# Block products of a two-layer graph network: contraction tile outside, four accumulation banks at a time

## The chip, the core and the metric

The program runs on one core of a Trainium2 chip. The core has a matrix engine (TensorE; PE in the profile, with its weight loads as PEld), VectorE (DVE), ScalarE (ACT), GpSimd (POOL), and SyncE (SP), which here only issues transfers (DMAs). The metric is the device time of one execution in microseconds. Three runs of the kernel before took 1319.18, 1322.54 and 1323.46 us; the median is 1322.54.

## The reference

Eight batches of a graph with 2048 nodes and 128 features, and one 2048 x 2048 adjacency matrix for both layers, with values above zero only on its edges.

```python
h = jnp.maximum(_layernorm(x, axis=-1), 0.0)
x = x + _L0_gnn_ref(h, adj, adj, L0_gnn_Theta1, L0_gnn_bias)
h = jnp.maximum(_layernorm(x, axis=-1), 0.0)
x = x + _L1_gnn_ref(h, adj, L1_gnn_w, L1_gnn_a_src, L1_gnn_a_dst)
# layer 0: hops x1 = A'x0, x2 = 2 A'x1 - x0, taken twice with the same A;
#          out = relu([x0, x1, x2, x1, x2] @ Theta1 + bias)
# layer 1: h = x @ w; e[i, j] = leaky_relu(h[i].a_src + h[j].a_dst), only where a > 0;
#          out = softmax_j(e) @ h
```

Since both adjacency arguments are the same matrix, layer 0 is Z0 + A'(Z1 + A'Z2) with three projections Z0, Z1, Z2 of the normalised input: two hops, each one product of the 2048 x 2048 matrix with a 2048 x 1024 one.

## The kernel before

**Products.** The batches are split in two halves of four, so a row of 128 nodes is a tile of 128 x 512 (four batches by 128 features). Each hop is a product of 2 x 2 blocks, done with seven block products instead of eight, which takes sums of adjacency blocks and sums of factor blocks: 14 products in all, 0 to 6 for the first hop and 7 to 13 for the second. A block product has 8 output tiles `m` and 8 contraction tiles `k`. For precision each operand is split in a high and a low part, and three matmuls (high by high, high by low, low by high) are added up.

**Chunks and slots.** The adjacency block comes in 16 *chunks* of 128 x 512, 224 for the 14 products. A chunk is fetched by SyncE (`load_chunk`), for some products added to a second chunk on GpSimd (`make_sum`, products 2, 3, 5 and 6, whose sums are also stored for later products by `store_sum`), split by ScalarE (`high`) and VectorE (`low`), and used by TensorE (`chunk`, 12 matmuls). Four buffers rotate in each step. All engines run through the same numbered *slots*, one to a chunk, each engine with its own order of steps within a slot; tables and small functions (`project_slot`, `parts_slot`, `turn_slot`, `closing_slot`, `c_slot`) say in which slot a step stands. Nothing else orders the work: each engine runs its list in order and waits on semaphores.

Before the change a chunk is one output tile by four contraction tiles: chunk 2m and 2m + 1 make output tile `m`, in one of two accumulation banks (`acc`). The whole factor (eight `k`) is needed in the first two chunks of a product and until its last. Its halves stand in a ring of 12 tiles (`RING`), so that four of the next product's tiles are made early and the other four at the end of the product.

**Jobs.** A projection job (`JOBS`, 32 of them) takes one tile of x: statistics on VectorE, normalisation on ScalarE, four transposes and twelve matmuls on TensorE, each recorded as two rows (`transposes`, `project_a`). Its three results go to Z2, which stays on chip (`keep_z2`), and to Z1 and Z0 in one staging buffer, which GpSimd's queue stores to memory (`store_z`). Eight jobs stand ahead of chunk 0, eight more in every second chunk of product 0, the rest in every chunk after that. When a result block of a hop is complete, `close` on GpSimd adds Z1 or Z0, loaded again by `load_z`. In the second hop 32 further jobs follow the closes: `residual` with statistics, normalisation, transposes, `project_c`, and stores of x1 and of g, the input of layer 1.

**Masks.** GpSimd compares 64 adjacency chunks with zero (`make_mask`), SyncE has each turned by a transposing DMA (`turn_mask`) and stored (`store_mask`); layer 1 reads the turned mask as `mt`.

**Layer 1.** Eight batches; for each, VectorE makes 16 weight tiles of 128 x 2048 (`weights`, line 932), and TensorE uses each for 16 matmuls (line 1137). Factors of a batch come from the maximum over all nodes (`own`, `reduce_max` on GpSimd, `clip`, `factor`, `scale`). The first batch starts after the last chunk, with the last four jobs between its weight tiles.

Of the kernel before, what the change touches and what calls it, by code (L numbers as in the profile page):

```python
# [23 lines left out]
F32 = mybir.dt.float32  # L24
F32R = mybir.dt.float32r
# [41 lines left out]
CHUNKS = 2 * TILES  # L67
PRODUCTS = 14
# [6 lines left out]
MASKS = {0: 0, 1: 1, 2: 2, 4: 3}  # L75
MASK_BLOCK = ((0, 0), (0, 1), (1, 0), (1, 1))
# [5 lines left out]
RING = 12  # L82
# [9 lines left out]
def project_slot(j):  # L92

    return j - TILES if j < TILES else 2 * (j - TILES) if j < NT else j - 1
# [31 lines left out]
def turn_slot(n, k):  # L126

    return (n - 1) * CHUNKS + 2 * k + (2 if n == 2 else 1)
# [8 lines left out]
def layers(nc, wide, x, adj, theta, bias, gw, a_src, a_dst, z_dram, s_dram, mt_dram, x1_dram, g_dram, ds_dram, pad_dram, out):  # L137

    ctx = ExitStack()
    with ctx:  # L140
# [12 lines left out]
        with nc.sbuf_tensor("g1", [P, NT, GE], F32) as g1:  # L153
            pass
        sb("room", [P, TILES, W])
        with nc.sbuf_tensor("parts", [P, RING, 2, W], F32R) as parts:
            pass
        x1_t = sb("x1_t", [P, 2, NT, D])
# [8 lines left out]
        z_st = sb("z_st", [P, 2, W])  # L167
# [22 lines left out]
        acc = [ps[:, s, :] for s in range(2)]  # L190
        PS_T = (2, 0)
        PS_Z2 = (3, 1)
        PS_Z1 = (4, 6)
        PS_Z0 = (5, 7)
        PS_G = (6, 7)
# [4 lines left out]
        z_flat = z_st[:, :, :].rearrange("p a w -> p (a w)")  # L200
# [27 lines left out]
        z_out = [sem(f"z_out{hop}") for hop in range(2)]  # L228
# [13 lines left out]
        chunk_used = sem("chunk_used")  # L242
        turned = sem("turned")
# [43 lines left out]
        adj_v = adj.rearrange("(k p) (w c) -> w p k c", p=P, c=P)  # L287

        def adjacency(block, r):
            i, j = block  # L290
            k = TILES * j + KQ * (r % 2)
            return adj_v[TILES * i + r // 2, :, k:k + KQ, :]
# [8 lines left out]
        def ring(n, k):  # L301
            return (TILES * n + k) % RING

        def mask_place(c):
            n, r = divmod(c, CHUNKS)
            i, j = MASK_BLOCK[MASKS[n]]
            return TILES * i + r // 2, (TILES * j + KQ * (r % 2)) * P
# [15 lines left out]
        def _(sp):  # L323
            def load_x(j):
# [6 lines left out]
                else:  # L331
# [3 lines left out]
                    else:  # L335
                        sp.wait_ge(x1_out[s], (j - JOBS) // 4 * DMA)
                sp.dma_start(xt[:, s], x_v[half, t]).then_inc(x_in[s], DMA)

            def load_chunk(c):
# [3 lines left out]
                if c >= Q:  # L343
# [4 lines left out]
                    if before // CHUNKS in MASKS:  # L348
# [1026 lines left out]
```

## Time and profile before

| | |
|---|---|
| median of three runs | 1322.54 us |
| the profiled execution | 1320.02 us, span 1318.3 us, mean granted clock 0.987 |
| TensorE, matmul rows | 1245.1 us busy, 94% of the span |
| TensorE, weight loads | 1115.2 us, 85% |
| VectorE | 911.9 us, 69% |
| ScalarE | 466.4 us, 35% |
| GpSimd | 380.9 us, 29% |
| transfers | 220.08 MB, mean 167 GB/s |

The busy time of TensorE is the union of rows whose ends overlap, so that 94% is not 94% of its peak. The chain of waits on the page covers only the last 2.5 us of the program and says nothing on the products; how the span divides, and who waits for whom in each part, is read from the views by stage. A row says: start, duration, engine, line, operation, what it writes and reads, and in brackets how long its engine was idle before it and who ended that.

### The profile page before, as it was taken

How to read it: one execution, taken by the hardware profiler on the slowest of the kernel's cores; microseconds unless marked ns; L12 is line 12 of the kernel's file. 1: busy time of each engine (PE TensorE's matmuls, PEld its weight loads, DVE VectorE, ACT ScalarE, POOL GpSimd, SP SyncE). 2: the span in 40 equal slices, each digit the busy share in tenths (PEclk: the TensorE clock that was granted, in tenths of full speed). 3: DMA queues.
4: the chain of work that ended last, by engine and by line, in shares of the span. 5: the costliest groups of instructions: out<-in, count | busy, mean ns of one | idle time of the engine just before them, and what ended most of it. 6: DMA issues, size and time to landing. Idle time of an engine off the chain costs nothing. (4 is left out here: it accounts for less than half of the span.)

```text
span 1318.3 us, 21924 instructions
## 1 busy us (share of the span) xinstructions
PE 1245.1 (94%) x8069; PEld 1115.2 (85%) x8069; DVE 911.9 (69%) x1502; ACT 466.4 (35%) x1033; POOL 380.9 (29%) x380
## 2 busy tenths in 40 slices
PE   5899887979999999999999997899999999999997
PEld 5788776758878778888888876799999999999997
DVE  5646663758766654885689884868777777777773
ACT  6766563322322334563246664421011120101111
POOL 2554356765766630330023443310000000000000
PEclk9999999999989999999999999899999999999999
DMA  6699778898999963663357998432140403213011
GB/s 172 213 239 216 205 209 244 236 285 258 222 276 294 292 200 104 201 195 109 96 171 229 325 307 296 127 120 96 34 129 0 128 6 122 96 32 128 0 33 33
DMA packets 263619, 220.08 MB, mean 167 GB/s; under 512 B 46768, under 2 KB 221776, under 8 KB 262512
## 3 DMA queue, kind: packets, MB, share of 16 engines
q1 hardware_dynamic: 251264, 177.85, 47.2%
q0 software_dynamic: 12272, 41.18, 8.8%
q8 instruction: 45, 0.74, 0.2%
q14 instruction: 38, 0.31, 0.1%
HBM read 143.20 MB, written 67.39 MB: 160 GB/s over the span
## 5 line engine op out<-in xcount | busy, mean ns | idle before, releaser
L1137 PE MATMUL ps<-g,wt 128*128 128x129 f32 (+1 forms) x4096 | 462.9, 276 | 2.4 <-ACT scaled L778 1.3
L1137 PEld LDWEIGHTS ps<-g,wt 128*128 128x128 f32 x4096 | 460.7, 192 | 4.1 <-ACT scaled L778 1.5
L1122 PE MATMUL ps<-parts,a_hi 128*128 128x512 f32 x896 | 362.2, 404 | 16.4 <-DVE parts L803 11.8
L1124 PE MATMUL ps<-parts,a_lo 128*128 128x512 f32 x896 | 352.4, 393 | 0.0
L1123 PE MATMUL ps<-parts,a_hi 128*128 128x512 f32 x896 | 352.2, 393 | 0.0
L795 DVE TENSOR_TENSOR a_lo<-a_raw,a_hi 128x512 fp32r<-128x512 f32 x224 | 182.2, 814 | 186.2 <-ACT a_hi L613 184.8
L613 ACT ACTIVATE a_hi<-a_raw 128x512 fp32r<-128x512 f32 x224 | 140.7, 628 | 273.4 <-PE ps L1124 171.3
L1122 PEld LDWEIGHTS ps<-parts,a_hi 128*128 128x128 f32 x896 | 170.3, 190 | 56.0 <-DVE parts L803 15.4
L1124 PEld LDWEIGHTS ps<-parts,a_lo 128*128 128x128 f32 x896 | 169.9, 190 | 36.8
L1123 PEld LDWEIGHTS ps<-parts,a_hi 128*128 128x128 f32 x896 | 170.5, 190 | 32.2
L932 DVE SCALAR_TENSOR_TENSOR wt<-a_raw,rq,mt 128x2048 f32<-128x2048 f32 x64 | 149.2, 2349 | 39.8 <-PE ps L1137 39.8
L932 DVE SCALAR_TENSOR_TENSOR wt<-s_b,rq,mt 128x2048 f32<-128x2048 f32 x64 | 149.0, 2347 | 35.7 <-PE ps L1137 35.1
L525 POOL TENSOR_TENSOR blocks<-blocks,zin 128x512 f32<-128x512 f32 x64 | 85.8, 1341 | 289.0 <-DVE blocks L837 115.3
L634 ACT ACTIVATE h<-xt,nmr,rstd 128x128 f32<-128x128 f32 x256 | 105.5, 484 | 69.3 <-DVE nmr L872 69.0
L1080 PE MATMUL ps<-t_cat,ht 128*128 128x128 f32 x768 | 97.7, 287 | 19.5 <-DVE z_st L881 17.2
L1080 PEld LDWEIGHTS ps<-t_cat,ht 128*128 128x128 f32 x768 | 93.9, 201 | 24.8 <-issue 20.8
L515 POOL TENSOR_TENSOR a_raw<-a_raw,xt 128x512 f32<-128x512 f32 x64 | 89.9, 1404 | 60.5 <-DMA xt<-sum_scratch 41.6
L803 DVE TENSOR_TENSOR parts<-blocks,parts 128x512 fp32r<-128x512 f32 x112 | 90.1, 823 | 19.7 <-ACT parts L677 19.7
L778 ACT ACTIVATE scaled<-ps,rden 128x128 f32<-128x128 f32 x128 | 33.9, 415 | 196.8 <-DVE rden L954 196.8
L565 POOL DMA_DIRECT2D out<-x_t x7 | 8.4, 1200 | 303.7 <-DVE x_t L964 256.3
L508 POOL TENSOR_SCALAR mask<-a_raw 128x512 bf16<-128x512 f32 x48 | 75.5, 1574 | 29.7 <-DMA a_raw<-in_adj 29.1
L677 ACT ACTIVATE parts<-blocks 128x512 fp32r<-128x512 f32 x112 | 66.9, 620 | 1.4 <-DVE blocks L815 1.4
(85 smaller groups left out, 812.5 us busy)
## 6 DMA issues: line engine op xcount, KB each, us to landing
a_raw<-in_adj SPq DMA_DIRECT2D x160, 256.0 KB, 3.2
xt<-in_x SPq DMA_DIRECT2D x64, 256.0 KB, 3.4
z_scratch<-z_st POOLq DMA_DIRECT2D x64, 256.0 KB, 3.4
zin<-z_scratch SPq DMA_DIRECT2D x64, 256.0 KB, 4.0
sum_scratch<-a_raw SPq DMA_DIRECT2D x64, 256.0 KB, 4.4
a_raw<-sum_scratch SPq DMA_DIRECT2D x64, 256.0 KB, 3.1
g<-g_scratch SPq DMA_DIRECT2D x8, 1040.0 KB, 8.3
mask_scratch<-mask_t SPq DMA_DIRECT2D x64, 128.0 KB, 3.1
```

What stands on the lines that cost most here:

```text
L515: nc.gpsimd.tensor_tensor(a_raw[:, q, :], a_raw[:, q, :], second[:, q, :], ALU.add if n == 5 else ALU.subtract).then_inc(sum_ready, 1)
L525: nc.gpsimd.tensor_tensor(tile, tile, zin[:, s, :], ALU.add).then_inc(closed, 1)
L613: nc.scalar.activation(a_hi[:, q].rearrange("p k c -> p (k c)"), a_raw[:, q, :], ACT.Copy).then_inc(hi_ready, 1)
L634: done = nc.scalar.activation(h[:, j % 2, D * b:D * (b + 1)], xt[:, s, b, :], ACT.Relu, bias=nmr[:, s, b:b + 1], scale=rstd[:, s, b:b + 1])
L795: nc.vector.tensor_tensor(a_lo[:, q].rearrange("p k c -> p (k c)"), a_raw[:, q, :], a_hi[:, q].rearrange("p k c -> p (k c)").bitcast(F32), ...
L803: nc.vector.tensor_tensor(parts[:, slot, 1, :], factor_tile(n, k), parts[:, slot, 0, :].bitcast(F32), ALU.subtract).then_inc(part_ready, 1)
L932: nc.vector.scalar_tensor_tensor(wt[:, u, :], s_b[e], rq[:, e, 0, bass.ds(jj * NW + u, 1)], mt[:, jj * NW + u, :], ALU.max, ALU.mult).then ...
L1080: last = nc.tensor.matmul(ps[:, bank, D * b:D * (b + 1)], h_t, t_cat[:, m, :], start=True, stop=True)
L1122: nc.tensor.matmul(acc[m % 2], a_hi[:, q, kk, :], hi, start=k == 0, stop=False)
L1123: nc.tensor.matmul(acc[m % 2], a_hi[:, q, kk, :], lo, start=False, stop=False)
L1124: last = nc.tensor.matmul(acc[m % 2], a_lo[:, q, kk, :], hi, start=False, stop=k == TILES - 1)
L1137: last = nc.tensor.matmul(ps[:, t // PER, col:col + GC], wt[:, u, P * t:P * (t + 1)], g[e][:, jj * NW + u, 0:GC], start=opens, stop=True, ...
```

## The change

**What a chunk is.** A chunk becomes four output tiles by one contraction tile: 128 rows of the matrix by 512 columns in one piece of 2 KB a partition, where it was four pieces of 512 bytes. In a product, chunks 0 to 7 run over `k` for output tiles 0 to 3, chunks 8 to 15 for tiles 4 to 7. Four tiles accumulate at a time, each in a bank of its own: eight banks rotate in products 2 to 6, four in products 0 and 1, five from product 7 on. Four output tiles are complete in the last chunk of each half (`done_slot`), where their adds now stand together, and the closes follow one a slot. A factor tile is needed in one chunk of each half; tile `k` of the next product takes its place after chunk 8 + k.

**Jobs.** One job a slot from slot -2 on, with one set of four banks; the z staging buffer is doubled. Layer-1 jobs come two slots apart from the end of each half, so that the last ones stand in slots 224 to 238, in batch 0 of layer 1, which is written out in full. The reduction, clipping and scaling for batch 1 stand there as well, and `g1` has memory of its own.

**Masks.** The four mask blocks are made in products 0, 1, 4 and 10 instead of 0, 1, 2 and 4; in product 10 the chunk is loaded a second time for it, since the product itself reads a stored sum. A turned mask chunk is stored in 512 pieces of 256 bytes instead of 128 of 1 KB, one slot later than before.

```diff
-MASKS = {0: 0, 1: 1, 2: 2, 4: 3}
+MASKS = {0: 0, 1: 1, 4: 2, 10: 3}
+APART = 10
-    return j - TILES if j < TILES else 2 * (j - TILES) if j < NT else j - 1
+    return j - 2
+def done_slot(n, m):
+    return n * CHUNKS + TILES * (m // MT + 1)
-    return (7 * (group // 4) + CLOSING[group % 4]) * CHUNKS + 2 * m + 2
+    return done_slot(7 * (group // 4) + CLOSING[group % 4], m) + m % MT
-    return closing_slot(JOBS + v)
+    return closing_slot(JOBS + v) + v % MT
-        return k - TILES + 1
-    return (n - 1) * CHUNKS + (2 * k + 4 if k < TILES // 2 else 15 if k < 6 else 16)
+        return k - 1
+    return (n - 1) * CHUNKS + TILES + k + 1
+def acc_bank(n, m):
+    if n < 2:
+        return m % MT
+    if n < 7:
+        return (bank_turn(n, m) + MT) % 8
+    return bank_turn(n, m) % 5
...
-        adj_v = adj.rearrange("(k p) (w c) -> w p k c", p=P, c=P)
+        adj_v = adj.rearrange("(k p) (w c) -> k p w c", p=P, c=MT * P)
-            return adj_v[TILES * i + r // 2, :, k:k + KQ, :]
+            return adj_v[TILES * j + r % TILES, :, 2 * i + r // TILES, :]
...
-                sp.dma_start(mt_dram[w, :, column:column + KQ * P], mask_t[:, q, :]).then_inc(mask_out[q], DMA)
+                sp.dma_start(mt_dram[w:w + MT, :, column:column + P].rearrange("w c p -> c w p"),
+                             mask_t[:, q, :].rearrange("c (w p) -> c w p", w=MT)).then_inc(mask_out[q], DMA)
-                if 0 <= c - 4 < LAST and (c - 4) // CHUNKS in MASKS:
-                    store_mask(c - 4)
+                if 0 <= c - 5 < LAST and (c - 5) // CHUNKS in MASKS:
+                    store_mask(c - 5)
...
-                if s == 214:
+                if s == 212:
                     reduce_max(0, 0)
+                if s == 230:
+                    reduce_max(1, 1)
...
-                for kk in range(KQ):
-                    k = r % 2 * KQ + kk
-                    if m == 0:
-                        pe.wait_ge(part_ready, TILES * n + k + 1)
-                    slot = ring(n, k)
-                    hi, lo = parts[:, slot, 0, :], parts[:, slot, 1, :]
-                    nc.tensor.matmul(acc[m % 2], a_hi[:, q, kk, :], hi, start=k == 0, stop=False)
+                if mg == 0:
+                    pe.wait_ge(part_ready, TILES * n + k + 1)
+                hi, lo = parts[:, k, 0, :], parts[:, k, 1, :]
+                for mm in range(MT):
+                    m = MT * mg + mm
+                    if k == 0:
+                        open_bank(n, m)
+                    nc.tensor.matmul(acc(n, m), a_hi[:, q, mm, :], hi, start=k == 0, stop=False)
```

`open_bank` waits until the copy or the add of the tile that used the bank before is done; `acc_before` finds that tile.

**TensorE, the program's start.** First before, up to the first chunk (a job's transposes are line 1066, its projection line 1080, a chunk's matmuls lines 1122 to 1124):

```order
L1066 MATMUL ps<-ident,h 128x128 x4
L1080 MATMUL ps<-t_cat,ht 128x128 x12
L1066 MATMUL ps<-ident,h 128x128 x4
L1080 MATMUL ps<-t_cat,ht 128x128 x12
L1122 MATMUL ps<-parts,a_hi 128x512
L1123 MATMUL ps<-parts,a_hi 128x512
L1124 MATMUL ps<-parts,a_lo 128x512
```

These are the seventh and eighth projection; six stand ahead of them. Then the changed kernel from its first row (the lines are 1133, 1146, and 1201 to 1203):

```order
L1133 MATMUL ps<-ident,h 128x128 x8
L1146 MATMUL ps<-t_cat,ht 128x128 x12
L1133 MATMUL ps<-ident,h 128x128 x4
L1146 MATMUL ps<-t_cat,ht 128x128 x12
L1201 MATMUL ps<-parts,a_hi 128x512
L1202 MATMUL ps<-parts,a_hi 128x512
L1203 MATMUL ps<-parts,a_lo 128x512
```

Six jobs have moved behind the first chunk.

**VectorE, the middle of product 10.** Before (line 795 makes a chunk's low part, 822 a factor sum, 847 and 848 are the two adds of an output tile, 803 a factor's low part):

```order
L795 TENSOR_TENSOR a_lo<-a_raw,a_hi 128x512
L847 TENSOR_TENSOR blocks<-ps,blocks 128x512
L848 TENSOR_TENSOR blocks<-ps,blocks 128x512
L795 TENSOR_TENSOR a_lo<-a_raw,a_hi 128x512
L822 TENSOR_TENSOR blocks<-blocks 128x512
L795 TENSOR_TENSOR a_lo<-a_raw,a_hi 128x512
L847 TENSOR_TENSOR blocks<-ps,blocks 128x512
L848 TENSOR_TENSOR blocks<-ps,blocks 128x512
```

One output tile is added every two chunks. In the changed kernel, around the end of the product's first half (851 for 795, 877 for 822, 902 and 903 for the adds):

```order
L851 TENSOR_TENSOR a_lo<-a_raw,a_hi 128x512
L877 TENSOR_TENSOR blocks<-blocks 128x512
L902 TENSOR_TENSOR blocks<-ps,blocks 128x512
L903 TENSOR_TENSOR blocks<-ps,blocks 128x512
L902 TENSOR_TENSOR blocks<-ps,blocks 128x512
L903 TENSOR_TENSOR blocks<-ps,blocks 128x512
L902 TENSOR_TENSOR blocks<-ps,blocks 128x512
L903 TENSOR_TENSOR blocks<-ps,blocks 128x512
L902 TENSOR_TENSOR blocks<-ps,blocks 128x512
L903 TENSOR_TENSOR blocks<-ps,blocks 128x512
L851 TENSOR_TENSOR a_lo<-a_raw,a_hi 128x512
```

The eight adds of four output tiles stand in a row between two chunks' low parts.

**VectorE, the end of product 13.** Before (920 is the scaling of batch 0's g, 932 a weight tile, 845 the add of an output tile, 894 to 858 a residual with its statistics):

```order
L920 TENSOR_TENSOR g<-g,rq 128x16x128
L932 SCALAR_TENSOR_TENSOR wt<-s_b,rq,mt 128x2048
L845 TENSOR_TENSOR blocks<-ps,blocks 128x512
L870 RECIPROCAL rstd<-sd 128x4
L872 SCALAR_TENSOR_TENSOR nmr<-mv,rstd 128x4
L894 SCALAR_TENSOR_TENSOR xt<-blocks,xt 128x512
L854 BN_STATS bst<-xt 128x6 x4
L858 BN_AGGR mv<-bst 128x2 x4
L932 SCALAR_TENSOR_TENSOR wt<-s_b,rq,mt 128x2048
L845 TENSOR_TENSOR blocks<-ps,blocks 128x512
```

In the changed kernel (976, 988, 900 and 950 to 913 in the same order):

```order
L976 TENSOR_TENSOR g<-g,rq 128x16x128
L988 SCALAR_TENSOR_TENSOR wt<-s_b,rq,mt 128x2048
L950 SCALAR_TENSOR_TENSOR xt<-blocks,xt 128x512
L909 BN_STATS bst<-xt 128x6 x4
L913 BN_AGGR mv<-bst 128x2 x4
L988 SCALAR_TENSOR_TENSOR wt<-s_b,rq,mt 128x2048
L900 TENSOR_TENSOR blocks<-ps,blocks 128x512 x4
```

The last four output tiles are added together, behind the scaling, two weight tiles and one residual.

## Rows read from the trace of the kernel before

**Rows 1.** Busy time by stage: start:end us, length, engines' busy us (rows), clock, DMA share, GB/s

```profile
0.00:51.60 51.60, 32.39 (x227) 29.80 (x228) 28.84 (x119) 33.47 (x79) 16.85 (x24) 0.97 0.63 178
51.60:124.30 72.70, 72.33 (x446) 63.69 (x445) 42.01 (x143) 50.13 (x111) 37.08 (x37) 1.00 0.93 231
124.30:235.40 111.10, 95.89 (x611) 83.77 (x610) 60.87 (x168) 59.20 (x134) 55.81 (x59) 0.98 0.79 219
235.40:478.10 242.70, 227.93 (x965) 183.40 (x964) 166.13 (x204) 71.44 (x120) 158.87 (x109) 0.97 0.93 266
335.00:378.50 43.50, 43.50 (x193) 35.97 (x192) 27.70 (x39) 12.62 (x21) 32.42 (x21) 1.00 1.01 242
478.10:842.60 364.50, 349.90 (x1687) 289.56 (x1685) 263.94 (x597) 184.46 (x405) 91.07 (x119) 0.99 0.61 195
842.60:906.40 63.80, 62.47 (x558) 62.28 (x558) 48.87 (x56) 15.06 (x35) 10.28 (x18) 1.00 0.31 98
```

**Rows 2.** Timeline of TensorE, product 0: two projections, two chunks between them

```profile
54.47 2.84 PE L1080 MATMUL ps<-t_cat,ht 128*128 128x128 f32 x24
...
63.09 2.84 PE L1080 MATMUL ps<-t_cat,ht 128*128 128x128 f32 x24
```

**Rows 3.** Timeline of the opening: first projection, first factor half

```profile
13.20 4.70 PE L1080 MATMUL ps<-t_cat,ht 128*128 128x128 f32 x24
...
21.76 0.69 DVE L803 TENSOR_TENSOR parts<-blocks,parts 128x512 fp32r<-128x512 f32 x1 [3.13 <-ACT parts L677]
```

**Rows 4.** Waits of product 1: who waited for whom, us, times, longest

```profile
PE ps L1080 <- DVE z_st L881: 14.5, 13, 3.7
...
DVE z_st L881 <- DMA z_scratch<-z_st: 41.7, 14, 7.5
```

**Rows 5.** Waits of TensorE, products 2 to 6

```profile
PE ps L1122 <- DVE parts L803: 10.2, 6, 3.1
```

**Rows 6.** Two lines in product 5: count, ns min/median/max, first and last start

```profile
L515 POOL TENSOR_TENSOR a_raw<-a_raw,xt x12: 1276/1295/1717, 384.0 to 417.8; 128x512 f32<-128x512 f32 x12
...
L1122 PE MATMUL ps<-parts,a_hi x49: 389/389/389, 395.7 to 428.4; 128*128 128x512 f32 x49
```

**Rows 7.** DMA issues of products 5 and 6: count, KB, us to landing

```profile
sum_scratch<-a_raw SPq DMA_DIRECT2D x30, 256.0 KB, 4.7
```

**Rows 8.** DMA issues of product 4

```profile
mask_scratch<-mask_t SPq DMA_DIRECT2D x14, 128.0 KB, 2.7
```

**Rows 9.** DMA issues of the whole span, from the page

```profile
a_raw<-in_adj SPq DMA_DIRECT2D x160, 256.0 KB, 3.2
...
a_raw<-sum_scratch SPq DMA_DIRECT2D x64, 256.0 KB, 3.1
g<-g_scratch SPq DMA_DIRECT2D x8, 1040.0 KB, 8.3
```

**Rows 10.** Timeline of SyncE, one chunk of product 4

```profile
349.46 1.19 SPq L380 DMA_TRANSPOSE mask_t<-mask  x1
350.70 0.59 SPq L388 DMA_DIRECT2D mask_scratch<-mask_t  x1
351.38 0.38 SPq L355 DMA_DIRECT2D a_raw<-in_adj  x1
```

**Rows 11.** Timeline of VectorE, product 13: an add and its successor

```profile
809.16 0.68 DVE L845 TENSOR_TENSOR blocks<-ps,blocks 128x512 f32<-128x512 f32 x1
809.76 0.17 DVE L870 RECIPROCAL rstd<-sd 128x4 f32<-128x4 f32 x1
```

**Rows 12.** Timeline of product 13: GpSimd after its reduction, VectorE behind it

```profile
816.31 1.28 POOL L525 TENSOR_TENSOR blocks<-blocks,zin 128x512 f32<-128x512 f32 x1 [8.41 <-issue]
...
817.63 0.69 DVE L894 SCALAR_TENSOR_TENSOR xt<-blocks,xt 128x512 f32<-128x512 f32 x1 [7.50 <-POOL blocks L525]
```

**Rows 13.** Timeline of product 13: residual, scaling, weight tile; a layer-1 projection

```profile
829.36 0.68 DVE L894 SCALAR_TENSOR_TENSOR xt<-blocks,xt 128x512 f32<-128x512 f32 x1
...
831.27 2.26 DVE L920 TENSOR_TENSOR g<-g,rq 128x2048 f32<-128x2048 f32 x1
833.45 2.35 DVE L932 SCALAR_TENSOR_TENSOR wt<-s_b,rq,mt 128x2048 f32<-128x2048 f32 x1
...
836.84 1.05 PE L1091 MATMUL ps<-w_ext,ht 128*128 128x130 f32 x8
```

More of the change, by code:

```diff
@@ L189, in layers @@
         ps = ctx.enter_context(nc.psum_tensor("ps", [P, 8, 512], F32))
[L190 to L195, printed above, removed]
+        PS_T, PS_Z2, PS_Z1, PS_Z0 = 4, 5, 6, 7
+        PS_TC, PS_G = 5, (6, 7)
         second = xt[:, :, :, :].rearrange("p s b f -> p s (b f)")
@@ L227, in layers @@
         z0_staged = sem("z0_staged")
-        z_out = [sem(f"z_out{hop}") for hop in range(2)]
+        z_out = [[sem(f"z_out{hop}{e}") for e in range(2)] for hop in range(2)]
         g_staged = sem("g_staged")
@@ L360, in load_chunk @@
                 if n in SECOND_RAW:
-                    slot = second[:, q, :].rearrange("p (k c) -> p k c", k=KQ)
-                    sp.dma_start(slot, adjacency(SECOND_RAW[n], r)).then_inc(second_in[q], DMA)
+                    sp.dma_start(second[:, q, :], adjacency(SECOND_RAW[n], r)).then_inc(second_in[q], DMA)
                 else:
@@ L473, in _ @@
             sp.dma_start(x1[0], x1_v[0, 0]).then_inc(x1_in[0], DMA)
-            for k in range(1, HB):
+            sp.wait_ge(stored[1], DMA)
+            sp.dma_start(x1[1], x1_v[0, 1]).then_inc(x1_in[1], DMA)
+            for k in range(2, HB):
                 load(0, k, k % 2, k // 2)
@@ L565, in store @@
                 pool.dma_start(out_v[b], x1[e]).then_inc(stored[e], DMA)
-            for s in range(-9, LAST + 9):
+            for s in range(-5, LAST + NT):
                 if 0 <= s + 5 < LAST and (s + 5) // CHUNKS in MASKS:
@@ L751, in _ @@
                         deviation(JOBS + v)
-                for n in range(PRODUCTS):
+                for n in range(1, PRODUCTS):
                     for k in range(TILES):
@@ L779, in divide @@
                     last.then_inc(bank_free, 1)
-            with act.Fori(0, B // 2 - 1) as i:
+            divide(0, 0)
+            factor(1, 0)
+            divide(0, 1)
+            with act.Fori(1, B // 2 - 1) as i:
                 for e in range(2):
@@ new lines, in _ @@
+                if s == 212:
+                    own(0, 0)
+                if s == 219:
+                    clip(0, 0)
+                if s == 222:
+                    scale(0, 0)
+                if 222 <= s < 222 + NW:
+                    u = s - 222
+                    dve.wait_ge(chunk_used, LAST - TILES + 2 * u + 2)
+                    weights(0, 0, 0, range(u, u + 1))
+                elif 222 + NW <= s < 222 + NT:
+                    jj, u = divmod(s - 222, NW)
+                    weights(0, 0, jj, range(u, u + 1))
@@ L1025, in _ @@
+                if s == 229:
+                    own(0, 1)
+                if s == 235:
+                    clip(0, 1)
+                if s == 237:
+                    scale(0, 1)
+                if s >= 222 + NT:
+                    u = s - 222 - NT
+                    weights(0, 1, 0, range(u, u + 1))
                 for v in range(JOBS):
@@ L1115, in chunk @@
[L1115 to L1124 removed]
+                mg, k = divmod(r, TILES)
@@ L1144, in _ @@
             pe.wait_ge(ident_ready, 2)
-            for s in range(-9, LAST + 8):
-                if s == -8:
+            for s in range(-3, LAST + NT):
+                if s == -2:
                     pe.wait_ge(set_up, 5)
```

365 lines of the change are left out of this document (195 added, 170 removed).

## The prediction

> **What bounds the kernel now.** I read the split of the span by stage first, then TensorE's waits in each stage, then the timeline of the engine each wait names. By stage [rows 1]: an opening to 51.6 us in which eight projection jobs run before the first block product; products 0 and 1 with the other 24 jobs (72.7 and 111.1 us); products 2 to 6 (242.7); products 7 to 13 with the layer-1 jobs (364.5); batch 0 of layer 1 (63.8). The other seven batches are not touched by the change, and TensorE is busy all through them.
>
> The reader is to see what an undisturbed product costs: product 4 takes 43.5 us with TensorE busy throughout [rows 1], so a chunk (a sixteenth, 12 matmuls) is 2.72. Five such are 217.5, and the stage of products 2 to 6 takes 25.2 more. Of that, 10.2 are waits of TensorE for the halves of the next product's factor [rows 5]; the rest are smaller waits and matmuls at the lower clock that follows them (granted clock 0.97 there, 1.00 in product 4 [rows 1]). Product 1 has 15 jobs; its waits are for z staging: VectorE waited 41.7 us for the store of the one z buffer to land, and TensorE 14.5 for VectorE [rows 4]. So the kernel is bound by TensorE where it is undisturbed, and some 100 us of the first 842.6 are not.
>
> **Opening and products 0 and 1.** Now two jobs run ahead instead of eight, and one in each chunk after that. Job 0's projection is done at 17.9, and its factor half was ready at 22.45 [rows 3]; nothing of that chain changes, so the first chunk starts at about 22.4 instead of 51.6. What a chunk with a job costs where TensorE never waits: two chunks and one job take 63.09 - 54.47 = 8.62 us [rows 2], less 2.72 is 5.90. Thirty of them are 177, two bare chunks 5.4, and 2.5 for the hand-over to product 2: the stage ends at 207.3 instead of 235.4, **28 less**. This holds if one set of four banks for the jobs is enough. The copies out of it must be done in the chunk that TensorE runs between two projections, and the second z buffer must take the store's landing off the path. In product 1 VectorE was busy for 60.9 of 111.1 us and ScalarE for 59.2 [rows 1]: some 4 us a job each, under 5.9, so I take 5.90 as the pace. Bounds of the pace: 5.90 below; above, product 1 as it ran, 111.1 less one bare chunk over 15 jobs, 7.2 (39 us more over 30 chunks). I take the lower end, since the wait behind the upper one is the z buffer's.
>
> **Products 2 to 6.** With the contraction tile outside, a factor tile is free eight chunks before its successor is needed, so the 10.2 us and the clock they cost go. What is late next is the chain that makes matrix sums (load two chunks, add on GpSimd, store, reload the slot): in product 5 twelve sums start between 384.0 and 417.8, 3.07 us each, while TensorE takes 0.681 a weight group, 2.73 a chunk [rows 6]. Hidden so far by the stalls, this is 0.34 a chunk over 64 sum chunks: 22 us if nothing covers it, nothing if the lead built up ahead of product 2 and in product 4 does. The store that the slot waits for takes 4.7 us [rows 7]. The wider fetch cuts packets to a quarter; the landing rows differ little (3.2 us in 512-byte pieces, 3.1 in 2 KB ones [rows 9]), so I credit it with nothing by itself. One mask block also leaves product 2 for product 10, where SyncE then issues a second load a chunk: 1.19 + 0.59 + 0.38 + 0.38 = 2.54 [rows 10], inside the chunk's 2.72 as long as the gaps between issues are small; if they are 0.1 each, product 10 grows by 3, which the loads ahead of it cover. I take 4.5 of the 22, near the covered end, since the lead covers the first sums after each stall-free stretch: 217.5 + 4.5 = 222, **20.7 less**.
>
> **Products 7 to 13.** 7 x 43.5 = 304.5, and 25 of the 32 layer-1 jobs fall here instead of 28. One costs TensorE 1.05 for the projection [rows 13] plus its transposes, so between 1.05 and 1.65; I take 1.3: 32.5, together 337. New is a wait for banks: four tiles finish within one chunk, 0.68 apart, and only five banks rotate, so a tile's bank must be emptied within 2.72 us. VectorE's adds follow each other every 0.60 [rows 11]. A product with one add a tile keeps up; products 10 and 12 have two, 1.2 a tile, and fall behind by about 1 us a half: 4. ScalarE's copies in product 7: 1. Where a residual with its statistics (829.36 to 831.27, 1.9 us [rows 13]) stands ahead of the adds, I count half of it in eight halves: 8. Sum 350 against 364.5, **14.5 less**. The old stage holds a stall of the last product: GpSimd's max-reduction leaves it 8.41 us unready, and VectorE waited 7.50 for the next close [rows 12]. The change puts that reduction between two groups of closes.
>
> **Entry of layer 1.** At the end of product 13 VectorE has, from chunk 222 on, the scaling 2.26, two weight tiles at 2.35, a residual 1.9 and four adds 2.4 [rows 11, 13], 11.3 us, beside 5.4 of TensorE: **6 more**. Batch 0 takes three jobs more, 3 x 1.3: **4 more**. GpSimd's second reduction now falls in batch 0, with no close behind it that would need GpSimd set back, and the loads for batch 1 are issued by SyncE while it has no chunk to fetch; three jobs stand after the reduction, with a chunk of slack to the projections that wait for them. I cost both at nothing; if the reduction takes as long as the 8.41 of [rows 12] and nothing covers it, the job behind it holds TensorE up by about that once.
>
> **Sum.** -28 - 20.7 - 14.5 + 10 = -53.2. The profiled execution took 1320.02 (span 1318.3), which is 2.5 under the median of 1322.54: 1320.0 - 53.2 = **1267**.
>
> **Rivals.**
> *Mask stores block SyncE (the other side).* A mask tile is now stored in pieces of 256 bytes, 512 of them for 128 before. SyncE turns a mask only when the store of four chunks earlier has landed, which was issued three chunks earlier and is now issued two earlier. Turning takes SyncE 1.19 [rows 10], so a chunk takes at least (L + 1.2)/2 for a landing time L: 2.72 holds to L = 4.2. The store landed in 2.7 [rows 8]. An adjacency load of 512 pieces takes 3.2, the g load of 1040 KB 8.3 [rows 9]; L lies between 2.7 and 8.3, and I take 3.2, the row with as many pieces: no cost. At 6.4, twice that row, a chunk takes 3.8 and the 32 mask chunks of products 4 and 10 add 35: 1301. From L = 7.6 the gain is gone; at 8.3 it adds 65: 1332. For it: SyncE issues 1.19 + 0.59 + 0.38 a chunk there [rows 10], little room. Against: the kernel's short pieces so far land in the range of the long ones. The Trainium skill (DMA: Bandwidth & Descriptors, Specifications) says that below 512 bytes a transfer becomes a read-modify-write; by that rule the store would take about twice, the 1301 case. No row here shows a store to memory in pieces under 512 bytes.
> *The sum chain binds.* 22 instead of 4.5 in products 2 to 6: 1284. For it: the 3.07 above; against: product 4 lets the loads run ahead.
> *VectorE comes late to the five banks.* A full residual in each of 14 halves, 27 instead of 13: 1281. For it: four adds now come at once; against: it was busy for 263.9 of 364.5 us [rows 1].
> *The opening is paced by another engine than TensorE.* Half way to product 1's pace, 6.55 a chunk, adds 19.5: 1287; the whole way 39: 1306. For it: every chunk now has a job, where product 0 had one in every two, and TensorE, ScalarE and VectorE within 2 us of each other per job. Against: the 41.7 us of [rows 4] are the z buffer's, which is doubled.
> *Everything is covered.* No sum wait, half of the bank waits, no wait at the entry: 1267 - 4.5 - 6.5 - 6 = 1250.
>
> **Numbers.** Forecast 0.42, its own range 1256 to 1279; covered 0.12; sum chain 0.14; banks 0.10; mask stores at 1301 0.08; opening 0.07; mask stores slower 0.07. Range 1246 to 1303, which leaves out that last case and the far ends. Within 0.3% (about 4 us, what a measurement tells from no change) is only a point between the last two mask cases: 0.03; slower 0.07; faster 0.90.
>
> **What would show it.** Right: first chunk near 22; product 2 starting near 207; products 2 to 6 in 222 with no wait of TensorE for factor halves; products 7 to 13 near 350 with short waits for VectorE's adds, longest in 10 and 12; TensorE idle some 6 us ahead of layer 1. Wrong: SyncE waiting for mask stores and ScalarE for loads in product 4 or 10 (mask rival); long waits of ScalarE for GpSimd's sums with TensorE idle (sum rival); chunks of 6.5 or more in product 0 (opening).

## The result, and the profile after

The changed kernel takes 1282.75 us (median of four runs, 1281.45 to 1285.67) beside 1322.47 for the kernel before in the same set: a ratio of 0.9713, 95% interval 0.9693 to 0.9733. The forecast of 1267 was 15.75 us too low: the time lies above the range that went with the forecast itself (1256 to 1279), near two of the rivals (1281 and 1284).

| | |
|---|---|
| the profiled execution | 1282.1 us, span 1280.4 us, mean granted clock 0.993 |
| TensorE, matmul rows / weight loads | 1231.8 us, 96% of the span / 1109.2 us, 87% |
| VectorE / ScalarE / GpSimd | 896.2 / 465.5 / 382.2 us |
| transfers | 224.28 MB, mean 175 GB/s |

The split of the span of the changed kernel by stage has the columns of [rows 1]: start:end, length, busy us of TensorE, weight loads, VectorE, ScalarE and GpSimd with their rows, clock, DMA share, GB/s. The stages are: the opening; product 0; product 1; products 2 to 6; of these 4, 5 and 6 alone; products 7 to 13; of these 12 alone; batch 0.

```profile
0.00:24.80 24.80, 9.29 (x61) 8.74 (x61) 13.78 (x70) 13.74 (x33) 10.29 (x13) 1.00 0.79 199
24.80:118.80 94.00, 94.00 (x641) 85.10 (x641) 53.49 (x207) 71.81 (x166) 46.22 (x51) 1.00 1.00 233
118.80:206.70 87.90, 87.90 (x587) 79.06 (x586) 51.55 (x153) 56.85 (x127) 43.48 (x49) 1.00 0.91 243
206.70:445.30 238.60, 222.80 (x961) 179.98 (x960) 172.96 (x206) 72.05 (x122) 143.98 (x98) 0.99 0.90 262
294.20:337.70 43.50, 43.50 (x194) 36.03 (x193) 27.98 (x42) 12.19 (x21) 28.43 (x20) 1.00 1.11 221
337.70:391.30 53.60, 46.90 (x194) 36.42 (x192) 35.62 (x36) 14.69 (x26) 34.98 (x24) 0.97 0.91 284
391.30:445.30 54.00, 44.98 (x192) 35.63 (x193) 39.93 (x44) 16.64 (x30) 31.45 (x22) 1.00 0.84 271
445.30:799.60 354.30, 344.73 (x1649) 284.95 (x1649) 244.85 (x563) 177.03 (x379) 108.89 (x131) 0.99 0.71 223
...
682.00:736.60 54.60, 54.60 (x292) 46.40 (x290) 43.67 (x125) 37.24 (x89) 22.01 (x35) 1.00 0.89 310
...
799.60:867.00 67.40, 67.39 (x583) 67.39 (x584) 57.45 (x83) 22.91 (x55) 18.48 (x25) 0.96 0.34 104
```

In products 0 and 1 TensorE is busy for the whole length, and product 2 starts at 206.7, as forecast (207.3). Products 2 and 3 have 87.5 us and product 4 has 43.5, all but undisturbed. Products 5 and 6 then take 107.6, and undisturbed they would take 87.0: **20.6 us too many in two products**. (The expectations below count 107.7 and 20.7.) They took 99.6 before, so the change made these two slower and products 2 and 3 (99.6 before) faster. Products 5 and 6 of the kernel before:

```profile
378.50:429.00 50.50, 47.38 (x193) 37.63 (x193) 35.78 (x40) 14.53 (x25) 32.69 (x25) 0.93 0.96 291
429.00:478.10 49.10, 45.81 (x194) 37.07 (x193) 29.04 (x36) 15.71 (x27) 29.40 (x21) 0.97 0.88 282
```

The span in four parts, as forecast and in the trace:

| stretch | forecast | trace |
|---|---|---|
| to the start of product 2 | 207.3 | 206.7 |
| products 2 to 6 | 222 | 238.6 |
| products 7 to 13, with the wait ahead of layer 1 | 356 | 354.3 |
| layer 1 | 475.7 + 4 | 480.8 |

One term holds the miss: 16.6 us in products 2 to 6. In products 5 and 6 the waits of the changed kernel were these (engine, line, whom it waited for: us, times, longest), first those of product 5, then SyncE's over both products:

```profile
ACT a_hi L668 <- POOL a_raw L566: 41.8, 17, 3.9
DVE a_lo L851 <- ACT a_hi L668: 19.9, 8, 3.9
POOL a_raw L566 <- DMA xt<-in_adj: 18.1, 13, 3.3
PEld ps L1201 <- DVE a_lo L851: 9.6, 7, 3.1
...
SPq L386 <- DMA sum_scratch<-a_raw: 46.9, 31, 3.3
```

Read from the bottom: SyncE waits, for nearly every chunk, until the store of a sum has landed (line 386) before it loads that slot again; GpSimd's sum (566) then waits for the load; ScalarE's high part waits for the sum, VectorE's low part for that, and TensorE for the low part. One slot's round, chunk 8 of product 5 to chunk 12, can be followed in the timelines of SyncE and GpSimd (start, us):

```profile
354.01 0.33 SPq L400 DMA_DIRECT2D a_raw<-in_adj  x1
354.68 0.34 SPq L406 DMA_DIRECT2D xt<-in_adj  x1
...
359.55 1.29 POOL L566 TENSOR_TENSOR a_raw<-a_raw,xt 128x512 f32<-128x512 f32 x1 [1.28 <-DMA xt<-in_adj]
...
362.36 0.43 SPq L415 DMA_DIRECT2D sum_scratch<-a_raw  x1
...
368.02 0.33 SPq L400 DMA_DIRECT2D a_raw<-in_adj  x1
```

Load at 354.01, sum from 359.55 to 360.84, store issued at 362.36 behind other loads, next load of the slot at 368.02: 14.0 us for a round in which four chunks pass, 3.5 a chunk against TensorE's 2.72. That is theory **G**, the gate of the store.

Of the 20.6, 4.8 are lost in the last chunk of product 6, which takes 7.51 us (VectorE, then TensorE's first matmul of product 7):

```profile
443.88 2.48 DVE L900 TENSOR_TENSOR blocks<-ps,blocks 128x512 f32<-128x512 f32 x4
...
445.31 0.47 PE L1201 MATMUL ps<-parts,a_hi 128*128 128x512 f32 x1 [4.49 <-DVE blocks L900]
```

From product 7 on five banks rotate instead of eight, so its first tiles wait for the adds of product 6's last ones. In VectorE's list these stand behind low parts of product 7's first chunks, whose loads came late through the same gate. Behind the wait the granted clock is 0.75 from 445.3 to 452.0 us, and product 7 takes 46.1 us; it takes 44.5 in e1, e6 and e7 below, where that last chunk takes 3.56.

A second thing shows where closes and factor parts stand beside the sums. VectorE and GpSimd in the changed kernel, late in product 5:

```profile
372.95 1.28 POOL L566 TENSOR_TENSOR a_raw<-a_raw,xt 128x512 f32<-128x512 f32 x1 [2.30 <-DMA xt<-in_adj]
...
382.33 1.52 POOL L566 TENSOR_TENSOR a_raw<-a_raw,xt 128x512 f32<-128x512 f32 x1 [0.17 <-DMA xt<-in_adj]
383.82 1.74 POOL L576 TENSOR_TENSOR blocks<-blocks,zin 128x512 f32<-128x512 f32 x1
385.52 1.74 POOL L566 TENSOR_TENSOR a_raw<-a_raw,xt 128x512 f32<-128x512 f32 x1
...
373.52 0.68 DVE L902 TENSOR_TENSOR blocks<-ps,blocks 128x512 f32<-128x512 f32 x1
...
380.93 1.78 DVE L858 TENSOR_TENSOR parts<-blocks,parts 128x512 fp32r<-128x512 f32 x1
382.63 1.78 DVE L851 TENSOR_TENSOR a_lo<-a_raw,a_hi 128x512 fp32r<-128x512 f32 x1
384.33 1.78 DVE L858 TENSOR_TENSOR parts<-blocks,parts 128x512 fp32r<-128x512 f32 x1
```

VectorE's parts (851, 858) take 1.78 while GpSimd works, not the 0.69 of [rows 3], and start 1.70 apart; GpSimd's operations start 1.5 to 1.7 apart between them. The two engines take turns: for a chunk with a sum, a close, a low part and a factor's low part they need 3.40 us. VectorE's add at 373.52, which reads one operand from the accumulation banks, keeps its 0.68 although a sum runs beside it. The Trainium skill (SBUF — State Buffer, Who interferes with whom) says that a VectorE instruction with two inputs in SBUF, the memory in which the tiles stand, contends with a GpSimd instruction that reads SBUF, and that one with at most one such input, outside its 2-port modes, does not. The trace agrees with both halves: 1.78 for the parts, 0.68 for the add. That is theory **P**. Theory **B** is that the adds, now four to eight in a row, delay the low parts.

### The profile page after: what moved, and what is told of

The parts are those of the page before. It is cut to its first block and busy times, and to the rows that moved or that the text cites. A ratio compares the mean times of both kernels' runs of the same rounds, so it can differ in the third digit from the quotient of the medians.

```text
span 1280.4 us, 21882 instructions
## 1 busy us (share of the span) xinstructions
PE 1231.8 (96%) x8069; PEld 1109.2 (87%) x8069; DVE 896.2 (70%) x1502; ACT 465.5 (36%) x1031; POOL 382.2 (30%) x380
## 2 busy tenths in 40 slices
DMA packets 216772, 224.28 MB, mean 175 GB/s; under 512 B 79792, under 2 KB 148304, under 8 KB 215664
## 3 DMA queue, kind: packets, MB, share of 16 engines
HBM read 147.39 MB, written 67.39 MB: 168 GB/s over the span
## 5 line engine op out<-in xcount | busy, mean ns | idle before, releaser
L851 DVE TENSOR_TENSOR a_lo<-a_raw,a_hi 128x512 fp32r<-128x512 f32 x224 | 188.4, 843 | 165.4 <-ACT a_hi L668 164.3
L576 POOL TENSOR_TENSOR blocks<-blocks,zin 128x512 f32<-128x512 f32 x64 | 90.2, 1410 | 159.1 <-DMA zin<-z_scratch 85.3
L858 DVE TENSOR_TENSOR parts<-blocks,parts 128x512 fp32r<-128x512 f32 x112 | 95.5, 853 | 43.3 <-ACT parts L731 43.2
L689 ACT ACTIVATE h<-xt,nmr,rstd 128x128 f32<-128x128 f32 x256 | 105.2, 486 | 16.4 <-DVE nmr L927 16.1
L1146 PE MATMUL ps<-t_cat,ht 128*128 128x128 f32 x768 | 92.4, 278 | 0.9 <-ACT z_st L713 0.9
L1146 PEld LDWEIGHTS ps<-t_cat,ht 128*128 128x128 f32 x768 | 89.8, 194 | 1.2 <-issue 1.1
```

The source lines that it names most:

```text
L576: nc.gpsimd.tensor_tensor(tile, tile, zin[:, s, :], ALU.add).then_inc(closed, 1)
L689: done = nc.scalar.activation(h[:, j % 2, D * b:D * (b + 1)], xt[:, s, b, :], ACT.Relu, bias=nmr[:, s, b:b + 1], scale=rstd[:, s, b:b + 1])
L851: nc.vector.tensor_tensor(a_lo[:, q].rearrange("p k c -> p (k c)"), a_raw[:, q, :], a_hi[:, q].rearrange("p k c -> p (k c)").bitcast(F32), ...
L858: nc.vector.tensor_tensor(parts[:, k, 1, :], factor_tile(n, k), parts[:, k, 0, :].bitcast(F32), ALU.subtract).then_inc(part_ready, 1)
L1146: last = nc.tensor.matmul(ps[:, bank, D * b:D * (b + 1)], h_t, t_cat[:, m, :], start=True, stop=True)
```

## Experiments on products 5 and 6

**Own buffers for the sums (e1).** Each run is compared as a ratio to the kernel before in its own set (0.9713 for the changed kernel).

```diff
+ROOM = (5, 6)
...
+        def matrix(c):
+            if c // CHUNKS in ROOM:
+                return z_st[:, c % Q // 2, c % Q % 2, :]
+            return a_raw[:, c % Q, :]
...
-                    sp.wait_ge(split_ready, before + 1)
+                    if before // CHUNKS in ROOM:
+                        sp.wait_ge(sum_ready, sum_count(before))
+                    else:
+                        sp.wait_ge(split_ready, before + 1)
```

`make_sum` writes to, and `high`, `low` and `store_sum` read from, `matrix(c)`; such a load now stands ahead of `store_sum`. So the run changes two things at once, the buffer and SyncE's order, and does not divide its gain between them.

> The changed kernel takes 1282.75 us; its products 5 and 6 take 53.6 and 54.1 us where 43.5 each is undisturbed, 20.7 too many. Here the sums of products 5 and 6 are written to four buffers of their own (the z staging buffers, idle by then), so that a chunk's slot is loaded again as soon as its sum is made and no longer when the store of that sum has landed. Theory G (the gate of the store): one slot's round is 0.4 for the issue, 5.4 for the second load to land, 1.3 for the sum, 0.8 to 1.5 until the store is issued, 5.1 for it to land, 13.0 to 13.7 for four chunks, 3.3 to 3.4 a chunk against 2.72; without the gate products 5 and 6 fall to 88 to 92, and the time to about 1265. Theory P (GpSimd and VectorE hold each other up): VectorE's low parts took 0.69 alone and 1.31 where a GpSimd sum or close lay over them; 52 GpSimd operations of 1.29 and 56 of VectorE of 0.6 that read two tiles on chip make 101 us against 87, so at least 14 of the 20.7 stay: 1276 to 1280. Theory B (VectorE's adds in bursts of four to eight delay the low parts): most stays, 1280 to 1283.

1269.94 us, ratio 0.9639 (0.9615 to 0.9662). Products 5 and 6 take 47.8 and 47.1 us, from the unrounded starts 95.0 together (the expectations below count 94.9 and 7.9): 12.6 less, of which 4.0 are in the last chunk of product 6 (7.51 to 3.56). So G, with what hangs on it there, is the larger part, and 8.0 are something else.

**Closes on VectorE (e2), adds spread (e3), all three (e4).**

```diff
+ON_VECTOR = range(8, 32)
...
+                for i in ON_VECTOR:
+                    if closing_slot(i) + 2 == s:
+                        close_v(i)
```

> The 24 closes of the first hop's products 4, 5 and 6 are made on VectorE (two slots later in its list) instead of GpSimd; loads and everything else as in the changed kernel (1282.75 us). Theory P: 32 GpSimd operations of 1.29 and some 76 of VectorE of 0.6 make 87 instead of 101 us in products 5 and 6, so some 14 of the 20.7 lost there go: about 1269. Theory G: the round of a slot (13.3 us for four chunks) holds no close, so nearly all stays: 1279 to 1283. Theory B: VectorE gets more to do between low parts, so it gets worse: 1284 to 1288.

```diff
-                        if n % 7 and done_slot(n, m) == s:
+                        if n % 7 and add_slot(n, m) == s:
...
+def add_slot(n, m):
+    if 2 <= n < 6 or (n == 6 and m < MT):
+        return done_slot(n, m) + m % MT
+    return done_slot(n, m)
```

> VectorE's adds of products 2 to 6 (but for the last four tiles of product 6) stand one tile a slot instead of four tiles in one slot; nothing else changes against the changed kernel (1282.75 us). Theory B: the gaps that follow a burst are about 1.5 (chunk 3 of product 5), 3 (chunk 11 of product 5) and 3.5 (chunk 3 of product 6), so some 8 of the 20.7 go: about 1275. Theories G and P: the low parts come a little earlier but the chain of sums then binds in the same place, so 0 to 3 go: 1280 to 1283.

> The three edits together: sums of products 5 and 6 in four buffers of their own, closes of products 4 to 6 on VectorE, adds of products 2 to 6 one tile a slot. All theories: products 5 and 6 at 87 to 90 instead of 107.7, so 1263 to 1266. If the run with the buffers alone reaches the same within 3 us, the gate of the store was the whole cause (G); if only this one does, each of the causes hides behind the other.

The closes on VectorE made it worse than any theory had it: 1289.94 us, 0.9778 (0.9751 to 0.9805), products 5 and 6 at 114.0. SyncE's waits in those products of that kernel name the reason, which the edit brought in itself:

```profile
SPq L387 <- DMA sum_scratch<-a_raw: 41.3, 26, 3.4
SPq L443 <- DVE blocks L918: 15.5, 8, 3.4
```

The next z load waits for a close, which now comes later, and the loads of chunks stand behind that z load on SyncE. So this run says nothing for or against P. The spread adds alone gave 1283.17 us, 0.9735 (0.9709 to 0.9762), with 108.4 in products 5 and 6: no gain, so B is not what binds there while the gate stands. All three gave 1271.53, 0.9652 (0.9626 to 0.9678), with 96.0 in products 5 and 6, where every theory had 87 to 90, and not under the buffers alone; SyncE waited 26.9 us for closes in it.

**Closes later instead (e5, e6, e7).** The 16 closes of products 5 and 6 move into product 7, where no sum is made: alone, with the buffers, and with spread adds besides.

```diff
+    if 2 * TILES <= i < JOBS:
+        return 7 * CHUNKS + 1 + i - 2 * TILES
     group, m = divmod(i, TILES)
```

> The 16 closes of the first hop's products 5 and 6 (with their z loads) move out of products 5 and 6 into product 7, one a slot; the slots of the sums are as in the changed kernel (stores gate the reload; products 5 and 6 take 107.7 us there). The run with own buffers for the sums took 94.9 for products 5 and 6 and 13 to 14 us less in all. Theory G alone (the round of a slot, whatever else runs): products 5 and 6 stay above 103, time 0 to 4 under the changed kernel. Theory G and P together: without closes the pace of the sums is that of products 2 and 3, 2.97 a chunk (they lost 0.25 a chunk of lead there), and GpSimd's operations (36 of 1.29) with VectorE's two-tile ones (56 of 0.6) make 80 us, under the 87 there are: products 5 and 6 at 92 to 97, time 11 to 15 under the changed kernel (ratio to the kernel before 0.960 to 0.963).

> Own buffers for the sums of products 5 and 6 and the 16 closes in product 7. The buffers alone left 7.9 us in products 5 and 6: chunks of 3.4 in the second half of product 5 and of 5.2 after the eight adds in product 6. Theory P: there VectorE's low parts and factor parts (1.78 each, 0.69 alone) and GpSimd's sums and closes (1.74, 1.29 alone) take turns, 3.40 a chunk to the hundredth; without closes this goes, and products 5 and 6 take 88 to 91: 4 to 7 under the run with the buffers alone. If transfers in general were the limit there: 1 to 2 under it.

> The run before and, besides, VectorE's adds of products 2 to 6 one tile a slot. Theory B as what is left: products 5 and 6 at 87 to 89, 1 to 3 us under the run without it; if nothing is left for the adds to delay, the same within 1.

| | products 5 and 6 | ratio to the kernel before |
|---|---|---|
| changed kernel | 107.6 | 0.9713 (0.9693 to 0.9733) |
| closes in product 7 (e5) | 101.2 | 0.9674 (0.9638 to 0.9710) |
| own buffers (e1) | 95.0 | 0.9639 (0.9615 to 0.9662) |
| both (e6) | 88.2 | 0.9586 (0.9548 to 0.9625) |
| both, adds spread (e7) | 87.9 | 0.9575 (0.9543 to 0.9608) |

Products 5 and 6 in the last of these kernels, each by itself:

```profile
337.80:381.30 43.50, 43.50 (x193) 36.02 (x192) 32.34 (x36) 15.45 (x26) 33.83 (x23) 1.00 1.02 368
381.30:425.70 44.40, 43.72 (x194) 35.91 (x192) 29.22 (x43) 14.91 (x26) 14.89 (x11) 1.00 0.64 233
```

In these two products the two causes add up: the gate is worth 12.6 with the closes in place and 13.0 without them, the closes 6.4 and 6.8. For e5 G and P together had 92 to 97, from the pace of products 2 and 3; that was too kind to the gate, as SyncE still waited 49.5 us for stored sums to land there, with GpSimd busy for 46 us instead of 66. That transfers as such were short is excluded: product 5 now runs undisturbed at 368 GB/s, where it stalled at 284. What in a close counts, its time on GpSimd or its z load, these runs do not separate; the taking of turns at 3.40 a chunk points to the first, but that is not shown.

Over the whole stage of products 2 to 6 the gains are less even: 238.6 us in the changed kernel, 232.2 in e5, 226.0 in e1, 223.4 in e6 and 219.0 in e7. Spreading the adds is worth 0.4 in products 5 and 6, but in the profiled execution of e6 product 3 took 47.5 instead of 43.5, 5.0 and 4.4 in the two chunks behind its eight adds: a sum came late there, and the low part whose high part was ready at 277.8 started at 283.0, behind the adds. The same two chunks took 5.9 and 4.4 in u1 below, whose edit does not touch this stage. Product 3 took 43.5 to 44.2 in the other five kernels with the adds in a row and 43.5 to 43.9 in the four with spread adds. So the adds in a row leave a loss of some 4 us that comes and goes; the medians of e6 and e7 (1266.06 and 1262.22) would fit, but the intervals of their ratios overlap, so that is not shown.

## Experiments on the opening and on the entry of layer 1

**One z buffer (u1).** The forecast's reason for 5.9 us a chunk with a job was the second z buffer. Here it is taken back: both parities use `z_st[:, 0]`, and each staging waits for the store of the job before.

> The changed kernel with the z staging buffer single again: each job's two staging copies wait for the store of the job before. My reason for the opening (the wait of product 1 before was for the one buffer to land, 7.2 us a chunk with a job, 5.9 without the wait): products 0 and 1 go from 5.9 to between 6.6 and 7.2 a chunk, so 20 to 39 us more: 1303 to 1322. The rival, that the order of jobs and banks set the pace of before and one buffer is enough at one job a chunk: within 3 us of the changed kernel, 1280 to 1286.

1288.05 us, 0.9770 (0.9737 to 0.9804). Products 0 and 1 take 186.7 instead of 181.9, and all but three of the chunks with a job still take 5.9 to 6.2. The wait for the store to land is there (first row), and TensorE hardly sees it (second):

```profile
DVE z_st L937 <- DMA z_scratch<-z_st: 27.3, 14, 4.0
...
PE ps L1146 <- DVE z_st L937: 3.9, 4, 1.9
```

The 4.8 us lie outside what either side expected (20 to 39, or at most 3), but much nearer to the second. So one buffer did not make the 7.2 us of product 1 before. What did, the kernel before shows on GpSimd and ScalarE (first the waits of product 1, then one job in the timelines of the two engines):

```profile
POOL blocks L525 <- DVE blocks L837: 37.8, 7, 6.0
```

```profile
178.35 1.26 POOL L525 TENSOR_TENSOR blocks<-blocks,zin 128x512 f32<-128x512 f32 x1 [6.03 <-DVE blocks L837]
179.56 0.61 POOL L531 DMA_DIRECT2D z_scratch<-z_st  x1
...
173.05 0.60 ACT L650 ACTIVATE blocks<-ps 128x512 f32<-128x512 f32 x1 [2.76 <-PE ps L1080]
175.75 0.58 ACT L657 ACTIVATE z_st<-ps 128x512 f32<-128x512 f32 x1
```

GpSimd waits 6.03 us for an add, to make a close; the z store of the job, staged at 176.3, stands behind it and is issued at 179.56. And the staging itself (657) comes 2.70 after z2 was kept (650), although both read banks that were ready together. Two edits to the kernel before test this: the stores ahead of the close (b1), and then also the staging right behind the keeping of z2 (b2).

```diff
+                for j in range(JOBS):
+                    if project_slot(j) == s - 2:
+                        store_z(j)
                 for i in range(2 * JOBS):
                     if closing_slot(i) == s:
                         close(i)
...
                         keep_z2(j, k)
+                        if j >= TILES:
+                            stage_z1(j, 0)
...
```

> The kernel before, with one edit: in GpSimd's list of a slot the z stores of a job stand ahead of the close instead of behind it. With one z buffer in the changed kernel, a chunk with a job still took 5.9 us, so the buffer alone did not make the 7.2 of product 1 before. Theory H (a store held behind another wait): in product 1 before, GpSimd's closes waited seven times up to 6.0 us for VectorE's adds (37.8 in all), with the next job's z stores behind them; with the stores ahead product 1 falls from 111.1 to 95 to 102 us and the time by 9 to 16 (ratio 0.988 to 0.993). Theory Z (the landing of the store in the one buffer sets the pace): product 1 stays within 3 of 111, the ratio at 0.998 to 1.002.

> The kernel before with the z stores ahead of the close, and besides ScalarE's staging of z1 right behind its keeping of z2, as the changed kernel has it; in the list of before four normalisations and more stand between the two. With the stores ahead alone, product 1 took 105.2 us: z1 was staged at 175.39 where z2 was kept at 172.70, and GpSimd's store waited for it; in the changed kernel with one z buffer the two stand 0.5 apart and a chunk with a job takes 5.9. Theory S (ScalarE's list delays the store, so the landing in the one buffer comes late): the round of the buffer gets 2.1 us shorter, product 1 falls from 105.2 to 93 to 98, the time to 0.983 to 0.988 of the kernel before. Theory Z (the landing in one buffer sets 6.5 a chunk wherever the staging stands): product 1 within 3 of 105, ratio 0.990 to 0.994.

b1: 1311.92 us, 0.9923 (0.9900 to 0.9947), product 1 at 105.2: GpSimd's order was worth 5.9, less than expected. b2: 1303.18, 0.9868 (0.9846 to 0.9890), product 1 at 94.2. In b2, the stage of product 1, and then the timeline of TensorE with two projections there:

```profile
124.00:218.20 94.20, 91.67 (x611) 81.61 (x610) 55.84 (x165) 57.59 (x131) 55.36 (x58) 1.00 0.89 244
```

```profile
150.84 2.84 PE L1082 MATMUL ps<-t_cat,ht 128*128 128x128 f32 x24
156.72 2.84 PE L1082 MATMUL ps<-t_cat,ht 128*128 128x128 f32 x24
```

One job every 5.88 us, with one z buffer and the fetch in 512-byte pieces: 15 of these and a bare chunk of 2.72 are 90.9, so the kernel before lost 20.2 us in product 1, and 16.9 of them came from the order of two lists.

**The entry of layer 1 (e9 alone, e8 with all).** VectorE's end of product 13 in the changed kernel, and TensorE's first weight tile:

```profile
788.17 0.18 DVE L925 RECIPROCAL rstd<-sd 128x4 f32<-128x4 f32 x1 [4.87 <-ACT sd L680]
...
788.46 2.28 DVE L976 TENSOR_TENSOR g<-g,rq 128x2048 f32<-128x2048 f32 x1
790.66 2.34 DVE L988 SCALAR_TENSOR_TENSOR wt<-s_b,rq,mt 128x2048 f32<-128x2048 f32 x1
...
794.85 2.32 DVE L988 SCALAR_TENSOR_TENSOR wt<-s_b,rq,mt 128x2048 f32<-128x2048 f32 x1
797.08 2.48 DVE L900 TENSOR_TENSOR blocks<-ps,blocks 128x512 f32<-128x512 f32 x4
...
799.61 0.80 PE L1218 MATMUL ps<-g,wt 128*128 128x129 f32 x2 [3.03 <-DVE blocks L900]
```

The last slot takes 9.5 us on TensorE where 2.7 is its work. Ahead of the adds stand two weight tiles, the scaling, a residual, and 4.87 us in which VectorE waits for ScalarE's deviation, which stands behind the factors there; between ScalarE's normalisation and the deviation's end at 788.14 lie two table loads (ACT_TABLE_LOAD) of 1.28 each, at 782.44 and 786.54. The edit puts scaling and first tile at the head of slot 222 and the second tile behind the adds:

```diff
+                if s == 222:
+                    scale(0, 0)
+                if s in (222, 224):
+                    u = (s - 222) // 2
+                    dve.wait_ge(chunk_used, LAST - TILES + 2 * u + 2)
+                    weights(0, 0, 0, range(u, u + 1))
...
```

> The changed kernel (1282.75 us) with the entry of layer 1 edited alone, as in the run before: the last slot 9.5 to between 3.5 and 5 us, 1277 to 1278.5 (ratio 0.966 to 0.968). If the start of layer 1 is held by something else than VectorE's list: within 1.5 of 1282.75.

> Own buffers for the sums of products 5 and 6, their 16 closes in product 7, adds of products 2 to 6 one tile a slot (1262.2 us, span 1258.0), and now the entry of layer 1: the scaling and the first weight tile of batch 0 stand ahead of the reciprocal that waited 4.87 us for ScalarE, and the second weight tile behind the four last adds. VectorE had 2.26 + 2.3 + 2.3 of work and that wait ahead of the adds, which TensorE waited for with its last slot of 9.5 us; the scaling can start at ScalarE's factor, 3.9 us earlier, and 2.3 leave the way: the last slot at 3.5 to 5, the span 4.5 to 6 shorter, 1256 to 1258 (ratio 0.950 to 0.954). If instead the closes and stores behind the adds, or the clock at the entry, set the start of layer 1, within 1.5 of 1262.

e9: 1277.58 us, 0.9672 (0.9647 to 0.9698); the last slot takes 3.8. In that kernel the scaling starts 1.36 after VectorE's own work, and TensorE hardly waits:

```profile
785.81 2.29 DVE L976 TENSOR_TENSOR g<-g,rq 128x2048 f32<-128x2048 f32 x1 [1.36 <-ACT g L762]
...
792.50 2.51 DVE L900 TENSOR_TENSOR blocks<-ps,blocks 128x512 f32<-128x512 f32 x4
...
795.06 3.84 PE L1222 MATMUL ps<-g,wt 128*128 128x129 f32 x32 [0.35 <-DVE blocks L900]
```

**e8, with every edit that helped, is the fastest: 1255.88 us, ratio 0.9507 (0.9486 to 0.9527), 4.9% under the kernel before and some 27 us under the changed one** (0.9713 - 0.9507, times 1321).

## The prediction, step by step

- **Opening and products 0 and 1, -28: size right, reason partly wrong.** First chunk at 24.8 where 22.4 was forecast: job 1's projection stands ahead of it and first waits 0.94 for ScalarE to empty job 0's bank. 5.9 a chunk, product 2 at 206.7. The 2.4 lost at the start were made up because the 2.5 counted for the hand-over to product 2 did not come, which is luck. But "the wait behind the upper one is the z buffer's" does not hold: u1 lost 4.8 us without the second buffer, not 20 to 39, and b2 reached 5.9 without it. The 41.7 us of VectorE's waits in [rows 4] named the store that landed last; it landed late because it was issued late, from GpSimd's and ScalarE's lists.
- **Products 2 to 6, -20.7: the step that failed is the size of the sum chain's term, 4.5 for what measured 21.1.** The factor waits of [rows 5] went, as said. The chain of sums was named as "what is late next", with its price of 22 and the pace of 3.07. The size taken was wrong: "the lead covers the first sums" held for products 2 and 3 (0.5 us over undisturbed) and used up the lead (a sum started 9.2 us ahead of TensorE's use of it at the end of product 2, 4.9 at the end of product 3); product 4 could rebuild only what four buffers hold, and products 5 and 6 lost 20.6. The stage is at 238.6; the rival "the sum chain binds" had 239.5 for it. That it comes so near is partly luck: it spread 0.34 a chunk over 64 chunks, where the loss was 0.64 a chunk over 32. A part of the mechanism was missing: 6.4 of the loss go with the closes, by their turns with VectorE's parts or by their z loads, which no step priced. Nor did a step price the wait for banks at the start of product 7. [Rows 1] had a sign of the turns: GpSimd was busy for 158.9 of 242.7 us in that stage, a larger share than in any other, beside 166.1 of VectorE. A reader who holds the rule of the Trainium skill named above (SBUF — State Buffer, Who interferes with whom) beside that row asks how much of the two can run at once.
- **Products 7 to 13, -14.5: total right, parts shifted.** Product 12 has eight jobs and no stall and takes 54.6, so a job costs (54.6 - 43.5) / 8 = 1.39, not 1.3: 34.7 for 25, where 32.5 was counted. Then 354.3 - 304.5 - 34.7 - 6.8 at the end leaves 8.3 for bank waits, copies and residuals, where 13 was counted; some 1.6 of it are the lower clock at the start of product 7. So the rival of VectorE's late adds, which had 27 here and 1281 in all, came near the time without its mechanism. In this stage the waits for banks that show are few (last adds of two-add products, then ScalarE's copies in product 7):

```profile
PEld ps L1201 <- DVE blocks L903: 4.6, 8, 0.7
PEld ps L1201 <- ACT blocks L674: 2.0, 2, 1.0
```

- **Entry of layer 1, +10: right in size.** The wait is 6.8 (6 forecast), batch 0 and the rest 5.1 more (4 forecast). The list of work ahead of the adds was right; VectorE's 4.87 us of waiting in it was not foreseen, and e9 shows that most of the 6.8 were a matter of order (9.5 to 3.8 in the last slot, 2.7 of it work). The second reduction, costed at nothing, cost nothing: TensorE is busy for 67.39 of the 67.40 us of batch 0.
- **Mask stores.** The rival fell: product 4 takes 43.5 us, TensorE never waiting, and product 10 45.2, where its wait is for VectorE's adds at the second half. The DMA issues of product 4, then of product 10, in the changed kernel (count, KB, median us to landing), beside 2.7 in [rows 8]:

```profile
mask_scratch<-mask_t SPq DMA_DIRECT2D x16, 128.0 KB, 3.1
...
mask_scratch<-mask_t SPq DMA_DIRECT2D x14, 128.0 KB, 2.9
```

  The 4.2 from which it would cost was not reached. The Trainium skill (DMA: Bandwidth & Descriptors, Specifications) names a read-modify-write for pieces below 512 bytes; the time of twice, the prediction's estimate from it, did not show in these stores.
- **The 2 KB fetch**, credited with nothing, was not tried by itself; b2 shows that product 1 did not need it.

## What to carry to other kernels

A stall that goes uncovers the next chain at its own pace: price that chain over all of its length, and count as lead only what the buffers hold. A buffer that is written, stored and loaded again is held by the round of all three, not by the slowest; a few idle tiles elsewhere can take the store out of it. And a wait for a transfer asks a second question: when was that transfer issued, and what stood ahead of it in the list of the engine that issued it.

## What was not expected of the hardware

- A 128 x 512 subtraction of two tiles in SBUF took VectorE 0.69 us alone and 1.78 beside a GpSimd sum or close, which itself went from 1.29 to 1.74; an add that reads a bank kept 0.68.
- Stores of 128 KB in 256-byte pieces landed in 2.9 to 3.1 us in products 4 and 10 of the changed kernel, in 1 KB pieces in 2.7 in product 4 of the kernel before.
- Product 5 ran undisturbed in e7 while the transfers moved 368 GB/s; the stalled one of the changed kernel had 284.
